# A decoder kernel whose instruction order comes from a planning function: new durations in the plan and three tables of rank offsets

**Profiler page.** The page is one execution under the profiler, slowest core; times in us unless marked ns, Lnnn a source line. Parts: engine busy times, 40 slices in busy tenths (PEclk is TensorE's granted clock), DMA queues, the critical chain, the costliest instruction groups (busy, mean ns, idle before and its releaser), DMA issues.

```text
span 979.7 us, 19032 instructions
## 1 busy us (share of the span) xinstructions
PE 807.2 (82%) x6202; PEld 436.0 (45%) x6202; DVE 660.3 (67%) x2253; ACT 485.3 (50%) x1000; POOL 341.1 (35%) x888
## 2 busy tenths in 40 slices
PE   2587899999997897786797998999999677997754
PEld 1254434434454353554554544444445343565433
DVE  6667788888767677555776857888867675736220
ACT  3322355556564473473363655555565444663512
POOL 8964112223245244333352422222243422423202
PEclk9788999999999899899989999999999898998765
DMA  6788803123056546338135404430324674021000
GB/s 207 156 208 178 140 6 58 35 40 75 9 126 120 129 72 126 75 75 134 44 79 91 118 15 93 87 59 19 61 79 100 130 124 82 18 60 15 6 5 5
DMA packets 124961, 79.79 MB, mean 81 GB/s; under 512 B 8312, under 2 KB 122176, under 8 KB 124736
## 3 DMA queue, kind: packets, MB, share of 16 engines
q1 hardware_dynamic: 124864, 78.59, 39.1%
HBM read 43.99 MB, written 32.90 MB: 78 GB/s over the span
## 4 chain that ended last, share of the span: by engine, by line
PE 51%; DVE 13%; DMA 13%; issue 7%; POOL 6%; SPq 6%; ACT 4%; DVEq 0%; POOLq 0%; ACTq 0%
PE ob L1265 8%; PE mb L1203 7%; DMA cT<-ctxT_dram 5%; PE eb L1231 5%; PE eb L1232 4%; PE side L1124 3%; PE side L1115 3%; DMA KS<-bounce 2%; PE side L1132 2%; DVE mx L1711 2%; DMA bounce<-scratch 2%; DVE junk L1703 2%; DMA QP<-mrow 2%; DMA QW<-bounce 2%; PE side L1178 1%
## 5 line engine op out<-in xcount | busy, mean ns | idle before, releaser
L1427 ACT ACTIVATE probs<-eb 128x512 f32<-128x512 f32 (+1 forms) x512 | 275.7, 568 | 232.3 <-PE eb L1232 113.9
L1703 DVE CUSTOM_DVE_ANT_0 junk<-mb,maskq_add 128x512 bf16<-128x512 f32 x256 | 168.9, 689 | 46.8 <-PE mb L1203 42.2
L1265 PE MATMUL ob<-probs,V 128*32 128x256 f32 (+1 forms) x2048 | 131.4, 375 | 1.9 <-ACT probs L1427 1.9
L1022 POOL TENSOR_SCALAR nm<-mx 128x8 bf16<-128x8 f32 x80 | 20.0, 250 | 267.7 <-DVE mx L1703 145.8
L1711 DVE TENSOR_REDUCE mx<-mb 128x1 f32<-128x512 f32 x128 | 83.5, 685 | 31.4 <-PE mb L1203 29.5
L1203 PE MATMUL mb<-KS,QP 128*128 128x512 bf16 x256 | 93.4, 404 | 11.3 <-DVE mx L1703 8.1
L1231 PE MATMUL eb<-maskk_add,identb 128*128 128x512 bf16 x256 | 98.9, 386 | 4.1 <-ACT probs L1427 2.6
L1232 PE MATMUL eb<-QP,KS 128*128 128x512 bf16 x256 | 98.6, 385 | 0.0
L1265 PEld LDWEIGHTS ob<-probs,V 128*32 128x32 f32 x2048 | 54.6, 109 | 61.2 <-issue 29.4
L931 POOL TENSOR_SCALAR rstd<-mv 128x2 f32<-128x2 f32 x64 | 16.5, 258 | 182.1 <-DVE mv L1490 180.6
L1305 ACT ACTIVATE hn<-X,nshift,rstd 128x128 f32<-128x128 f32 x80 | 35.0, 485 | 54.1 <-POOL nshift L938 54.0
(11 more groups left out here) (193 smaller groups left out, 1649.1 us busy)
## 6 DMA issues: line engine op xcount, KB each, us to landing
QP<-bounce SPq DMA_DIRECT2D x48, 256.0 KB, 5.4
KS<-bounce SPq DMA_DIRECT2D x32, 384.0 KB, 7.5
bounce<-scratch SPq DMA_DIRECT2D x48, 192.0 KB, 2.4
bounce<-scratch SPq DMA_DIRECT2D x64, 128.0 KB, 2.1
KS<-bounce SPq DMA_DIRECT2D x32, 192.0 KB, 5.7
bounce<-scratch SPq DMA_DIRECT2D x16, 384.0 KB, 2.6
cT<-ctxT_dram SPq DMA_DIRECT2D x16, 256.0 KB, 5.8
bounce<-scratch SPq DMA_DIRECT2D x16, 256.0 KB, 5.1
```

What stands on the lines that cost most here:

```text
L1265: ins = nc.tensor.matmul(bank[32 * j:32 * j + 32, S - n:S], v_of(core, kt, 4 * g + j), pr[:, (j % 2) * n:(j % 2 + 1) * n], start=(first_ a ...
L1427: nc.scalar.activation(probs[:, u % PROBS, 0:n], eb[:, u % 2, 0:n], ACT.Exp, scale=SCALE[core.p]).then_inc(probs_by[1], 1)
L1703: ins = V_.tensor_tensor_reduce(junk[:, e.n % 2, :], bank, maskq_add[:, t, :], 1.0, NEG_EXP, ALU.add, ALU.max, mx[slot][:, t, h:h + 1])
```

**Timings so far.**

| what | value |
|---|---|
| three runs | 983.37, 986.48, 993.52 us; median 986.48 us |
| span of the profiled execution | 979.7 us, 19032 instructions (no separate time is listed for this execution) |
| TensorE (PE) busy | 807.2 us, 82% of the span |
| VectorE (DVE) busy | 660.3 us, 67% |
| ScalarE (ACT) busy | 485.3 us, 50% |
| GpSimd (POOL) busy | 341.1 us, 35% |
| mean granted TensorE clock | 0.927 of full speed |
| chain of waits, by engine | PE 51%, DVE 13%, DMA 13%, issue 7%, POOL 6%, SPq 6%, ACT 4% |

**Reference program.**

```python
x = x + linear_attention(layernorm(x))            # phase 0: 16 heads, cumulative sums of k v
x = x + cross_attention(layernorm(x), ctx, mask)  # phase 1: 16 heads, 512 context rows, masked
x = x + mixture_of_experts(layernorm(x))          # 8 experts, the best 2 of each row
x = x + window_attention(layernorm(x))            # phase 2: 16 heads, causal, 128 rows back
x = x + diff_attention_block(layernorm(x), ctx)   # phase 3: 8 heads, softmax difference, ffn, 2 layernorms
x = x + ternary_ffn(x)                            # weights of -1, 0, 1; exact gelu
```

**Modification.** The diff changes `plan()` and its constants alone. The delay until another engine sees a result (`SEEN`) goes from 0.15 to 0.05 us; step durations, DMA landing times and the issue times of SyncE get other values, mostly longer; and each engine becomes free a little before its result exists (`LEAVES`). Three tables shift single choices: `URGENT` adds to the rank of all of one run's steps, `LATER` to that run's age (for the choice of the next run on a lane and among chain steps), `AFTER` to the age of a core in the choice of the next core of maxima. A key is a chain and a sequence, or a phase and a sequence. The rank of chain steps goes from 0 to 0.4, that of "keep" from 0.5 to 0.6. The durations of the other steps are rewritten in the same way as those shown.

```diff
-SEEN = 0.15
-MAX_PE, MAX_DVE = (0, 0.23, 0.22, 0.23), (0, 0.68, 0.72, 0.62)
-EXP_PE, EXP_BY, AV_PE = (0.3, 0.46, 0.36, 0.3), (0.62, 0.6, 0.5, 0.6), (1.2, 1.0, 0.8, 1.0)
-NM_POOL, TURN_PE, TURN_DVE, KEEP_ACT = 1.2, 0.22, 0.28, 0.58
-ROW_SP, ROW_LANDS, STACK_LANDS, SPREAD_LANDS, CTX_LANDS = 0.6, 2.2, 7.0, 3.0, 3.5
+SEEN = 0.05
+LEAVES = dict(pe=0.17, act=0.11, dve=0.08, pool=0.06, sp=0.0)
+MAX_PE, MAX_DVE = (0, 0.38, 0.33, 0.38), (0, 0.70, 0.64, 0.69)
+EXP_PE, EXP_BY = (0.39, 0.60, 0.60, 0.39), (0.69, 0.60, 0.60, 0.60)
+SHORT_PE, SHORT_BY = 0.38, 0.38
+AV_PE = (1.86, 1.17, 0.96, 1.17)
+NM_POOL, TURN_PE, TURN_DVE, KEEP_ACT = 1.28, 0.37, 0.28, 0.59
+ROW_SP, ROW_LANDS, SPREAD_LANDS, CTX_LANDS = (0, 1.65, 1.65, 2.82), 2.0, 2.0, 5.5
+STACK_LANDS = (5.7, 8.5, 5.7, 8.0)
...
-    return [("pe", "outputs", 0.65, ()), ("pool", "biased", 0.75, ()),
-            ("dve", "scaled", 0.95, ("outputs",)), ("pe", "scaled turned", 0.28, ("scaled",)), ("act", "scaled kept", 0.3, ("scaled turned",)),
-            ("pe", "projected", 0.5, ("scaled kept",)), ("dve", "updated", 0.45, ("projected", "biased"))]
+    return [("pe", "outputs", 0.62, ()), ("pool", "biased", 0.75, ()),
+            ("dve", "scaled", (1.16, 0.88, 0.88, 0.99)[p], ("outputs",)), ("pe", "scaled turned", 0.44, ("scaled",)),
+            ("act", "scaled kept", 0.37, ("scaled turned",)), ("pe", "projected", 0.62, ("scaled kept",)), ("dve", "updated", 0.5, ("projected", "biased"))]
...
-CTX_STEPS = [("sp", "ctx load", 0.6, ()), ("pe", "ctx", 0.9, ("ctx load",)), ("act", "ctx kept", 1.3, ("ctx",)), ("pool", "k parts", 3.3, ("ctx kept",)),
-             ("sp", "k spread 0", 0.6, ("ctx kept",)), ("sp", "k spread 1", 1.2, ("k parts",))]
+CTX_STEPS = [("sp", "ctx load", 0.6, ()), ("pe", "ctx", 1.03, ("ctx load",)), ("act", "ctx kept", 1.34, ("ctx",)), ("pool", "k parts", 3.07, ("ctx kept",)),
+             ("sp", "k spread 0", 0.55, ("ctx kept",)), ("sp", "k spread 1", 1.25, ("k parts",))]
...
-RANK = {"turn": -1, "nm": 0, "row": -1, "chain": 0, "keep": 0.5, "chain on TensorE": 1.5, "max": 2, "exp": 3, "av": 4}
+URGENT = {("end", 6): 3, ("to0", 4): 3, ("to0", 7): 3, ("to2", 1): 2, ("to2", 3): 1, ("to3", 0): -1, ("to3", 4): 3, ("to3", 5): 3}
+LATER = {("end", 1): -1, ("to0", 3): -1, ("to0", 4): -3, ("to1", 0): 3, ("to1", 6): 2}
+AFTER = {(1, 2): -3, (1, 5): -3, (2, 6): -2, (2, 7): 3, (3, 1): 2, (3, 3): -1, (3, 6): 1}
+RANK = {"turn": -1, "nm": 0, "row": -1, "chain": 0.4, "keep": 0.6, "chain on TensorE": 1.5, "max": 2, "exp": 3, "av": 4}
...
-                    c = min(found, key=lambda c: c[1])
+                    c = min(found, key=lambda c: c[1] + LATER.get((c[0], c[1]), 0))
...
-                max_core = min(found, key=lambda c: c.b - c.p)
+                max_core = min(found, key=lambda c: c.b - c.p + AFTER.get((c.p, c.b), 0))
...
-                        found.append((RANK["chain on TensorE" if e == "pe" else "chain"], run.b + CHAIN_OF.index(run.name), "chain", run, step))
+                        found.append((RANK["chain on TensorE" if e == "pe" else "chain"] + URGENT.get((run.name, run.b), 0), run.b + CHAIN_OF.index(run.name) + LATER.get((run.name, run.b), 0), "chain", run, step))
...
                 end = t + us
+                busy = t + us - LEAVES[e]
                 run.at[name] = end + SEEN
...
-                    run.new.stacked = end + STACK_LANDS
+                    run.new.stacked = end + STACK_LANDS[run.new.p]
...
-                free[e] = end
+                free[e] = busy
...
-                free[e] = t + ROW_SP * (1 if ev.core.p < 3 else 2)
+                free[e] = t + ROW_SP[ev.core.p]
...
-                free[e] = t + EXP_PE[core.p]
-                ev.made = free[e] + SEEN
+                us = SHORT_PE if core.p == 2 and ev.i >= 2 else EXP_PE[core.p]
+                free[e] = t + us - LEAVES[e]
+                ev.made = t + us + SEEN
```

More of the change, by code:

```diff
@@ L69 @@
 TERNARY = 10
+TERNARY_US = (2.2, 2.3, 1.35, 1.35, 1.4)
 PRELUDE = {
[L71 to L75, removed]
+    "pool": [("values 0", 4.1, (), 0.0), ("forms", 4.6, (), 0.0), ("values 1", 2.3, (), 0.0), ("window", 3.7, (), 0.0), ("values 2", 2.3, (), 0.0)]
+            + [(f"ternary {i}", TERNARY_US[i % 5], ("alpha",), 0.0) for i in range(TERNARY)],
+    "act": [("masks", 2.0, (), 13.0), ("lambda", 0.2, (), ROWS_LAND), ("magnitudes", 1.25, (), 16.0)],
+    "dve": [("keys 0", 3.9, (), 3.0), ("queries 0", 1.8, (), 0.0), ("own", 0.3, ("forms",), 0.0), ("keys 1", 2.3, (), 0.0), ("queries 1", 1.8, (), 0.0),
+            ("keys 2", 2.3, (), 0.0), ("queries 2", 1.8, (), 0.0), ("alpha", 0.6, ("magnitude sums", "lambda"), 0.0)],
     "pe": [("magnitude sums", 0.4, ("magnitudes", "forms"), 0.0), ("ready", 0.0, ("masks", "window", "alpha", "own"), 0.0)],
@@ L80, in finish_steps @@
 def finish_steps(p):
-    return [("pe", "outputs", 0.65, ()), ("pool", "biased", 0.75, ()),
-            ("dve", "scaled", 0.95, ("outputs",)), ("pe", "scaled turned", 0.28, ("scaled",)), ("act", "scaled kept", 0.3, ("scaled turned",)),
-            ("pe", "projected", 0.5, ("scaled kept",)), ("dve", "updated", 0.45, ("projected", "biased"))]
+    return [("pe", "outputs", 0.62, ()), ("pool", "biased", 0.75, ()),
+            ("dve", "scaled", (1.16, 0.88, 0.88, 0.99)[p], ("outputs",)), ("pe", "scaled turned", 0.44, ("scaled",)),
+            ("act", "scaled kept", 0.37, ("scaled turned",)), ("pe", "projected", 0.62, ("scaled kept",)), ("dve", "updated", 0.5, ("projected", "biased"))]
 def norm_steps(n, before):
-    return [("dve", "stats" + n, 0.8, before), ("pool", "root" + n, 1.6, ("stats" + n,)), ("act", "rows" + n, 0.8, ("root" + n,)),
-            ("pe", "turned" + n, 0.28, ("rows" + n,)), ("act", "turned kept" + n, 0.35, ("turned" + n,))]
+    return [("dve", "stats" + n, 0.84, before), ("pool", "root" + n, 1.63, ("stats" + n,)), ("act", "rows" + n, 0.88, ("root" + n,)),
+            ("pe", "turned" + n, 0.44, ("rows" + n,)), ("act", "turned kept" + n, 0.37, ("turned" + n,))]
 def take_steps(p):
@@ L93, in take_steps @@
     early = p in (1, 3)
-    steps = norm + [("pe", "q", 0.45 if early else 0.9, ("turned kept",)),
-                    ("act", "q kept", 0.75 if early else 1.6 if p else 1.6, ("q",)), ("pe", "v", 0.9 if early else 0.5, ("q kept",))]
+    steps = norm + [("pe", "q", 0.62 if early else 1.06, ("turned kept",)),
+                    ("act", "q kept", 0.91 if early else 1.58 if p else 1.50, ("q",)), ("pe", "v", 1.06 if early else 0.62, ("q kept",))]
     if p == 0:
[L97 to L100, removed]
+        steps += [("dve", "relu", 0.45, ("q kept",)), ("dve", "values", 1.09, ("v", "relu")), ("pe", "keys", 0.33, ("values",)),
+                  ("act", "part 0", 0.71, ("values",)), ("pool", "qf", 0.3, ("values",)), ("act", "keys kept", 0.27, ("keys",)),
+                  ("pool", "k parts", 1.96, ("part 0", "keys")), ("dve", "q parts", 1.45, ("part 0", "qf")), ("pe", "kv", 1.03, ("keys kept",)),
+                  ("dve", "kv kept", 0.68, ("kv",)), ("sp", "spread 0", 0.95, ("part 0",)), ("sp", "spread 1", 2.25, ("q parts", "k parts"))]
@@ L101, in take_steps @@
     else:
-        steps += [("dve", "q parts", 1.1, ("q kept",)), ("dve", "values", 0.8 if early else 0.4, ("v",))]
+        steps += [("dve", "q parts", 1.21, ("q kept",)), ("dve", "values", (0, 0.76, 0.48, 0.68)[p], ("v",))]
         if early:
-            steps += [("sp", "q spread 0", 0.6, ("q kept",)), ("sp", "q spread 1", 1.2, ("q parts",))]
+            steps += [("sp", "q spread 0", 0.55, ("q kept",)), ("sp", "q spread 1", 1.0, ("q parts",))]
         else:
-            steps += [("pool", "k parts", 2.0, ("q kept",)), ("sp", "spread 0", 1.2, ("q kept",)), ("sp", "spread 1", 2.4, ("q parts", "k parts"))]
+            steps += [("pool", "k parts", 1.96, ("q kept",)), ("sp", "spread 0", 0.95, ("q kept",)), ("sp", "spread 1", 2.25, ("q parts", "k parts"))]
@@ L107, in take_steps @@
     last = ("spread 0", "spread 1") if not early else ("k spread 0", "k spread 1", "q spread 0", "q spread 1")
-    return steps + [("sp", "stack", 2.4, last)]
-CTX_STEPS = [("sp", "ctx load", 0.6, ()), ("pe", "ctx", 0.9, ("ctx load",)), ("act", "ctx kept", 1.3, ("ctx",)), ("pool", "k parts", 3.3, ("ctx kept",)),
-             ("sp", "k spread 0", 0.6, ("ctx kept",)), ("sp", "k spread 1", 1.2, ("k parts",))]
+    return steps + [("sp", "stack", 3.3 if p == 3 else 2.65, last)]
+CTX_STEPS = [("sp", "ctx load", 0.6, ()), ("pe", "ctx", 1.03, ("ctx load",)), ("act", "ctx kept", 1.34, ("ctx",)), ("pool", "k parts", 3.07, ("ctx kept",)),
+             ("sp", "k spread 0", 0.55, ("ctx kept",)), ("sp", "k spread 1", 1.25, ("k parts",))]
@@ L113 @@
 EXPERT_STEPS = norm_steps(" 1", ("updated",)) + [
-    ("pe", "logits", 0.45, ("turned kept 1",)), ("dve", "logits kept", 0.4, ("logits",)), ("act", "gate exp", 0.8, ("logits kept",)),
-    ("dve", "gating", 2.9, ("gate exp",)), ("pe", "gates", 0.22, ("gating",)), ("act", "gates kept", 0.35, ("gates",)),
```

(41 more changed lines are left out.)

**Predicted.** The prediction took the kernel, where the change acts, as bound by TensorE running a fixed order. From 986.5 us it took 20 us for returned waits and 4 us for the tables: about 962 us, range 934 to 988 us.

**Outcome.** Run time went down by 4.7%.

The changed kernel takes 940.25 us (median of 4 runs, 939.69 to 946.55). The kernel before takes 987.95 us beside it (983.37 to 993.52, 4 runs). The ratio is 0.9526, with a 95% interval of 0.9474 to 0.9578: 4.7% faster, 47.7 us. The profiled execution took 939.69 us with a span of 937.8 us.

What follows compares the result with a forecast made beforehand.

Steps and rivals of the forecast that it cites:

- the larger term of the sum: TensorE's waits on delays the old plan set too short: a half of 40.4 us, some 20 us, comes back.
- the smaller one: Three tables spread runs of sequences 4 to 7 differently, may shorten dips and tail: about 4 us, not priced by rows.
- three kinds of waits of TensorE: TensorE waited 23.4 us for context loads, 11.4 us for rows of maxima, 5.6 us for stacked keys; together 40.4 us.
- the 807.2 us of busy time: TensorE, whole kernel: no instruction is removed, so 807.2 us of busy time stay and only idle time can move.
- The strongest way to the other side: Attention: tables meet other real times; one late item per core, 32 cores at about 0.9 us, adds 28 us, giving 991 us.

**Why the gain came, and why the forecast had the right side for the wrong reason.**

Main cause: the three tables of rank offsets bring the whole gain, by putting the runs of the eight sequences into an order whose planned end is early. The planned end is the moment at which `plan()`, in its own reckoning, lets the last step finish. With the new durations and the tables emptied the kernel took 999.63 us, 0.8% slower than before; with the tables it takes 940.25 us. Tables found by a separate search, with other entries but nearly the same planned end (873.2 against 873.8 us), took 940.39 us. What carries over, within some 15 us under one set of durations, is the planned end, as eight orders show:

| durations | tables | planned end, us | measured, us | difference, us |
|---|---|---|---|---|
| new | the change's | 873.8 | 940.25 | 66.5 |
| new | others, searched | 873.2 | 940.39 | 67.2 |
| new | one entry less (to0 of sequence 4) | 889.4 | 954.13 | 64.7 |
| new | one entry less (to3 of sequence 4) | 931.4 | 999.70 | 68.3 |
| new | empty | 920.1 | 999.63 | 79.5 |
| old | none (the kernel before) | 935.9 | 987.95 | 52.0 |
| old | searched for them | 904.4 | 957.53 | 53.1 |
| old | the change's | 959.7 | 1025.79 | 66.1 |

The last column is measured less planned; the kernel before was timed beside the change, and took 991.26 and 989.87 us beside the others. Under one set of durations the difference moves less than the planned ends: between 64.7 and 79.5 us with the new durations, while the planned ends cover 58 us. It is no exact law: the planned ends 920.1 and 931.4 us gave the same measured time, and on the old durations the change's tables ended 13 to 14 us later than the other two differences would give. These misses stay open.

Point by point:

- The forecast put the likeliest time at 962 us, some 24 us won, with a range of 934 to 988 us. The time lies in the range, and the gain of 47.7 us is twice the forecast. That the range holds it is luck: the larger term of the sum, 20 us for returned waits, is borne out by no run, and the smaller one, 4 us for the tables, stood for all of the gain.
- The forecast took three kinds of waits of TensorE, for context loads, rows of maxima and stacked keys, for delays that the old plan sets too short, and expected a half of their 40.4 us back. This step failed. The waits did go: the three kinds fell from 40.4 to 7.1 us, with the tables as with empty tables. But with empty tables nothing came back, 999.63 us against 991.26 us, and TensorE's idle time stayed at 171.1 us, against 172.5 us. The other side shows the same: with the old delays and tables searched for them the kernel still waited 21.3 us for context loads and 19.1 us for rows of maxima, and took 957.53 us, 33.7 us less than before. A wait of TensorE on a late load was not a price that could be taken off; with it gone, the time was lost elsewhere. What the delays give by themselves, without the other new durations, was not run. For the stacked keys the reading itself was wrong: their 5.6 us stand in front of score products of phase 0 (L1221 of the kernel before), for which the change shortens the planned landing from 7.0 to 5.7 us, and that wait went all the same.
- The forecast put about 4 us on the tables. This term failed by far: with the new durations they are worth 999.63 - 940.25 = 59 us. The forecast had no row for it, because a trace shows the order that was, not the better one that could have been. The plan itself had a figure: its own end is 920.1 us with empty tables and 873.8 us with the change's, 46 us apart, and that needs no run.
- The forecast let the 807.2 us of busy time stay. They did not. The busy time of the same 6202 matmuls was 828.4 us in the profile with empty tables (mean granted clock 0.910), 807.2 us before (0.927) and 790.6 us after (0.946). Between empty and full tables 37.8 of the 61.7 us of span are busy time and 23.9 us idle time. Busy time times clock is nearly the same in the three (754, 748 and 748 us), so the size agrees with the clock; that the clock makes the whole difference was not isolated. The kernel with the other tables reached the same time at a clock of 0.929, and fifteen executions of the unchanged kernel had clocks from 0.908 to 0.922.
- The strongest way to the other side was that tables fitted to planned times meet other real times, with a guess of 0.9 us for each core of attention that came from no row. It did not come true: measured less planned is 66.5 us with the tables and 79.5 us without them. What the runs do show is that tables moved to other durations cost time: on the old durations the change's tables took 1025.79 us, 34.5 us more than the unchanged kernel, of which the plan itself foretells 23.8 us (959.7 against 935.9 us).

Where the time sits: up to 500 us the kernels with and without tables, both on the new durations, have done about as much (3232 and 3282 matmuls). From 500 to 780 us the one with tables keeps TensorE at 268.88 of 280 us and a clock of 1.00 and does 2168 matmuls; the one with empty tables gets 250.23 us, a clock of 0.93 and 1870 matmuls, with VectorE and ScalarE less busy as well. So it meets the end with 1056 matmuls left, not 808, and needs 220 us, not 158 us. The stores of four of the eight outputs are issued by 561 us in both; the fifth follows at 806 us with the tables and at 841 us without, the last at 936 and 997 us. So the order tells on the last four sequences. Which of their dependences the tables loosen was not isolated.

The entries do not add up. Taking one of the eight entries out of `URGENT` cost 13.9 us for to0 of sequence 4, and 59.4 us for to3 of sequence 4, as much as emptying all three tables. `AFTER` does nothing in this set: without it `plan()` returns the same order, item for item; this was read from the order, and no kernel without it was run.

Left open: what the new durations add. The same kind of search ended at 957.53 us with the old durations and at 940.39 us with the new ones, one order each; that is too few to say whether the 17 us are the durations' or the searches' luck.

**What to carry to other kernels.**

When a program's order comes from a planning function, change the order and the durations separately: here the new durations without the tables were slower by 0.8%, and a search over the order by the planned end brought 3.4% even with the old ones. The plan's own end, worked out before any run, foretold the measured time of each order, less one constant for each set of durations, to within some 15 us. Before pricing a wait in a trace as time to be won, ask what the engine would do in its place; 33 us of waits vanished here, and the kernel was no faster. Treat such a table as one piece with the durations that it was found with, and search anew after either changes, since leaving out a single entry, in one of two cases, or putting the tables on other durations lost more than the gain.

**What the runs showed of the hardware that was not expected.**

After a long idle stretch TensorE's matmuls ran slower as well. The timeline of the kernel after, TensorE's items near the end (start, length in us, operation, idle before), and then three stretches with the granted clock in the third column from the right:

```profile
903.86 2.05 PE L1144 MATMUL side<-W,xs 128*128 128x128 f32 x16 [1.68 <-ACT xs L1424]
...
908.31 2.03 PE L1144 MATMUL side<-W,xs 128*128 128x128 f32 x16
920.06 0.69 PE L1053 MATMUL side<-ident,hn 128*128 128x128 f32 x2 [9.72 <-ACT hn L1317]
...
927.24 3.78 PE L1144 MATMUL side<-W,xs 128*128 128x128 f32 x16 [1.21 <-ACT xs L1424]
```

```profile
896.00:911.00 15.00, 11.96 (x68) 9.77 (x68) 2.10 (x9) 6.14 (x11) 3.39 (x6) 0.85 0.00 0
911.00:920.00 9.00, 0.00 (x0) 0.00 (x0) 3.05 (x14) 0.87 (x2) 4.41 (x11) 0.68 0.05 15
920.00:936.00 16.00, 10.49 (x42) 8.20 (x42) 0.77 (x3) 3.14 (x6) 1.59 (x3) 0.61 0.00 0
```

Sixteen equal matmuls took 2.03 us before an idle stretch of 9.72 us and 3.78 us after it; the granted clock fell from 0.85 to 0.61, both mixtures of its two levels, 2.4 and 1.2 GHz. The Trainium skill, "TensorE: Matmul & The Clock Gate", section "Part 1: The HAM clock gate (the "warmup" mystery)", puts it the other way round: the low clock is the resting state and activity lifts it. The trace agrees, 1.00 in the dense stretch from 500 to 780 us and 0.61 here. So this idle stretch was paid twice, as the wait and as slower matmuls behind it.

At the start of the trace the listed clock does not fit the matmuls. The first 25 us are listed at 1.00, yet the four matmuls of 128x256 at L1065 take 634 ns each there. That is the median of those of the same shape at L1136 between 920 and 924 us too, where the clock is listed at 0.50; at L1065 between 500 and 780 us they take 379 ns. So the lengths of equal matmuls are the safer sign there.
